# A group's head results on TensorE, moved between the first and the second turn of their step

### Which function is being tuned?

```python
qkv = x @ Wqkv + bqkv
q, k, v = jnp.split(qkv, 3, axis=-1)
scores = jnp.einsum('bhid,bhjd->bhij', q, k) * scale
scores = scores + alibi_causal_bias(s, NUM_HEADS)
attn = jax.nn.softmax(scores, axis=-1)
out = jnp.einsum('bhij,bhjd->bhid', attn, v)      # the heads' results
out = out.transpose(0, 2, 1, 3).reshape(b, s, NUM_HEADS * HEAD_SIZE)
return out @ Wo + bo
```

### Which lines change?

The matmuls of `av` stand behind turn 0 of the step, where they stood behind turn 2; turns 1 and 2 follow them. In steps without `av` the order is the same as before. No wait, no buffer and no instruction is added or taken away.

```diff
                     if LAG <= st < NH + LAG:
                         turn_probs(st - LAG, 0)
-                        turn_probs(st - LAG, 1)
-                    if LAG <= st < NH + LAG:
-                        turn_probs(st - LAG, 2)
                     if st in USE_AT:
                         g = USE_AT[st]
 ...
                         mm.then_inc(s_av, 1)
+                    if LAG <= st < NH + LAG:
+                        turn_probs(st - LAG, 1)
+                        turn_probs(st - LAG, 2)
                     for w, g, k in QK_AT.get(st, ()):
```

### What does the profiler show before the change?

The page is one execution under the profiler, slowest core; times in us unless marked ns, Lnnn a source line. Parts: engine busy times, 40 slices in busy tenths (PEclk is TensorE's granted clock), DMA queues, the critical chain, the costliest instruction groups (busy, mean ns, idle before and its releaser), DMA issues.

```text
span 1413.1 us, 18601 instructions
## 1 busy us (share of the span) xinstructions
PE 1357.1 (96%) x6792; PEld 1111.8 (79%) x6792; DVE 841.4 (60%) x1878; ACT 532.2 (38%) x1181; POOL 204.8 (14%) x220
## 2 busy tenths in 40 slices
PE   8989989999988699999999999999999999999997
PEld 5868877877866488888888888888888888888885
DVE  4866676676576578654565446547455556544555
ACT  3881882693594254231222123213123112212321
POOL 2451251142131155200000000000000000000000
PEclk9999999999999799999999999999999999999999
DMA  8832831842730344101102101011100110210100
GB/s 268 237 107 62 290 100 43 270 118 75 227 103 0 99 134 120 53 1 45 39 22 68 38 1 35 11 60 61 45 1 11 35 59 2 68 38 1 38 8 30
DMA packets 54299, 106.75 MB, mean 76 GB/s; under 512 B 6160, under 2 KB 15120, under 8 KB 52928
## 3 DMA queue, kind: packets, MB, share of 16 engines
q1 hardware_dynamic: 54208, 105.56, 24.3%
HBM read 73.99 MB, written 31.56 MB: 75 GB/s over the span
## 4 chain that ended last, share of the span: by engine, by line
PE 64%; DVE 1%; ACT 0%; DMA 0%; issue 0%; SPq 0%; POOLq 0%; POOL 0%; DVEq 0%
PE ring L1385 25%; PE acc L1456 24%; PE ring L1445 12%; PE ring L1409 1%; PE ring L1432 1%; PE acc L1502 1%; PE acc L1475 0%; DMA stage<-in_Wsu 0%; PE ring L1527 0%; DVE stats L1656 0%; DVE stage L1652 0%; DVE h_lo L1597 0%; DVE g_lo L1616 0%; DVE h L1610 0%; SPq L1241 0%
## 5 line engine op out<-in xcount | busy, mean ns | idle before, releaser
L1358 ACT ACTIVATE ring<-ring,b_sw 128x512 f32<-128x512 f32 x128 | 84.6, 662 | 375.7 <-PE ring L1445 375.7
L1610 DVE TENSOR_TENSOR h<-h,ring 128x512 f32<-128x512 f32 x128 | 87.5, 684 | 208.5 <-ACT ring L1358 208.4
L1385 PE MATMUL ring<-x_parts_hi,w_up_hi 128*128 128x512 f32 x512 | 201.7, 394 | 1.5 <-DVE w_up_lo L1568 0.9
L1385 PE MATMUL ring<-x_parts_hi,w_up_lo 128*128 128x512 f32 x512 | 200.0, 391 | 0.0
L1385 PE MATMUL ring<-x_parts_lo,w_up_hi 128*128 128x512 f32 x512 | 200.0, 391 | 0.0
L1344 ACT ACTIVATE h<-ring,b_up 128x512 f32<-128x512 f32 x128 | 88.2, 689 | 216.2 <-PE ring L1385 198.8
L905 DVE CUSTOM_DVE_ANT_0 a_probs<-a_s,a_dist 128x512 f32<-128x512 f32 (+3 forms) x256 | 110.2, 486 | 59.4 <-PE a_s L745 53.3
L547 ACT ACTIVATE a_probs<-a_probs,a_ntop 128x512 f32<-128x512 f32 (+3 forms) x256 | 140.2, 557 | 3.5 <-DVE a_ntop L905 3.5
L1596 DVE CAST h_hi<-h 128x512 fp32r<-128x512 f32 x128 | 54.5, 425 | 125.5 <-ACT h L1344 125.5
L1318 POOL TENSOR_SCALAR rstd<-mv 128x1 f32<-128x1 f32 x16 | 3.9, 245 | 815.2 <-DVE mv L1658 814.9
L1385 PEld LDWEIGHTS ring<-x_parts_hi,w_up_hi 128*128 128x128 f32 x512 | 96.5, 189 | 22.2 <-DVE w_up_lo L1568 1.7
(11 more groups left out here) (215 smaller groups left out, 2672.4 us busy)
## 6 DMA issues: line engine op xcount, KB each, us to landing
qk_parts<-a_nat SPq DMA_DIRECT2D x32, 512.0 KB, 4.3
a_stack_q<-qk_parts SPq DMA_DIRECT2D x48, 256.0 KB, 5.0
a_stack_k<-qk_parts SPq DMA_DIRECT2D x48, 256.0 KB, 7.0
wb<-expert_weights SPq DMA_DIRECT2D x48, 256.0 KB, 3.5
a_x<-in_x SPq DMA_DIRECT2D x4, 1024.0 KB, 9.2
x_rows<-a_x SPq DMA_DIRECT2D x16, 256.0 KB, 6.4
stage<-x_rows SPq DMA_DIRECT2D x16, 256.0 KB, 5.0
out_rows<-stage SPq DMA_DIRECT2D x16, 256.0 KB, 4.7
```

Of the source, the lines that this page charges most:

```text
L1358: act.activation(z[:], z[:], ACT.Silu, bias=b_sw[:, sw_of(u), m:m + 1]).then_inc(s_silu, 1)
L1385: mm = pe.matmul(bank(c, (f"h{m}", u))[:], w_up[a][:, u, k, m * P:(m + 1) * P], xt[b][:, k, :], start=(k == 0 and n == 0), stop=(k == KT - ...
L1610: dve.tensor_tensor(h[:, m, :], h[:, m, :], bank(c, (f"z{m}", u))[:], ALU.mult).then_inc(s_zread, 1)
```

### How fast was the old version?

| what | us |
|---|---|
| time, median of 3 | 1415.83 |
| the profiled execution, its own time | 1414.84 |
| its span | 1413.1 |
| PE (TensorE) busy over the span | 1357.1 |
| DVE (VectorE) busy | 841.4 |
| ACT (ScalarE) busy | 532.2 |
| POOL (GpSimd) busy | 204.8 |

### What did the forecast say?

TensorE and ScalarE were taken to set the pace by turns in the head steps, both over 92% busy. The sum was 1415.8 + 4 x 0.4 = 1417.4 us; the forecast given was 1417.2 us, range 1414.0 to 1421.0.

### Faster or slower?

Run time stayed within half a per cent, up by 0.15%.

The changed kernel takes 1417.98 us (median of 20 runs, 1416.63 to 1419.31) against 1415.61 us for the kernel before in the same runs (20, 1414.31 to 1417.72). The ratio is 1.0015, 95% interval 1.0009 to 1.0022: slower by 2.4 us, with 1.3 to 3.1 us inside the interval. The profiled execution took 1416.98 us.

A forecast was written before the change was run, and what follows sets the result against it.

The forecast's parts named there:

- What the results wait for: Steps 6, 10, 14: of the waits of `av`, only ScalarE's copy of `a_av` (line 572) ends later than those of the turns.
- Step 10 costs nothing: Step 10: a gap like step 14's, taken up one step on, where TensorE stood still 1.11 us for ScalarE's copy.
- Step 6 has no gap: Step 6: no idle time of TensorE expected in front of `av`.
- Step 14 has no slack: After step 14 ScalarE copies on the heels of TensorE's transposes (203.36 after 203.32); next scores come some 0.45 us later.
- The size: Whole kernel: about 0.4 us lost per sequence, 4 x 0.4 = 1.6 us.
- Sequence 4: Counted like the other three sequences, with a loss of about 0.4 us.
- The way to the other side: Earlier `av` moves VectorE's scaling and later spreads up: 0.3 us in each of 12 steps, 1412.2 us; faster by over 0.2%: 0.12.

### Why was the prediction right?

The main cause: with the matmuls of the heads' results right behind the first turn (the first portion of the transposed probabilities), TensorE waits for ScalarE's copy that empties their PSUM bank, a time that the second and third turn used to fill. In step 14 this wait is 0.46 us in sequences 1 to 3 and makes the step from head 14 to head 15 longer by 0.49 us (0.33 in sequence 4). With the new order in step 14 alone the kernel took 1417.91 us against 1415.64 us, the loss of the whole change (1417.98 against 1415.61 us).

- **What the results wait for.** The prediction named ScalarE's copy (line 572) as the one wait that ends later than those of the turns. The trace after names it eight times, 4.2 us in all. When a projection's copy on ScalarE was moved from step 12 to step 13 in sequences 1 to 3, so that the bank was empty before the first turn was over, the gap was gone there and the step from head 14 to 15 was 4.41 to 4.42 us with the new order and 4.45 us with the old. In all the kernel took 1417.02 us with the new order against 1417.40 us with the old. (The move itself costs both about 1 us: in the traces VectorE's cast of head results in sequence 1 then waits for GpSimd.) So the late second and third turn cost nothing that can be measured.
- **Step 10 costs nothing.** The prediction set a gap like that of step 14 against TensorE's stall of 1.11 us one step on. Measured: the gap is 0.68 us, larger than the 0.45 us expected, the stall goes down to 0.51 us, and the step from head 10 to 11 is as long as before. With the new order in steps 6 and 10 alone the kernel took 1415.27 us against 1415.64 us, no difference that can be measured.
- **Step 6 has no gap.** The prediction expected none, and in the trace after the results of step 6 start behind the first turn with no idle time for ScalarE's copy (in sequence 2 at 170.41 us).
- **Step 14 has no slack.** The prediction read it from ScalarE's copy in step 15, which follows the end of TensorE's transposes by 0.04 us. After the change ScalarE waits 0.57 us at that place. With five of the six matmuls of one product left out of step 14, about 1.2 us of TensorE's work, the gap of 0.46 us stayed and the step from head 14 to 15 was 4.27 to 4.28 us in either order. That shows the missing slack to be what makes the gap count there. The new order was still 1.0 us slower in all (1415.12 against 1414.14 us). In the traces of these two shortened kernels the delay comes back at step 17, where VectorE's cast waits for GpSimd, 0.47 us each in sequences 2 and 3; no run isolated this.
- **The size.** The sum was 4 x 0.4 = 1.6 us. The trace has 0.49 three times and 0.33 once, 1.8 us, of which 1.42 us is left at the last head, because the other steps of each sequence and the stretch behind it are together 0.03 to 0.14 us shorter. The medians differ by 2.4 us (1.3 to 3.1). The traces account for 1.4 us and, ahead of the first head, for 0.70 us where both kernels run the same instructions. What lies between 1.4 and 2.4 us is within the uncertainty of the times and was not settled. So the mechanism is shown, and the sum agrees with what the traces give to it; that the sum was 1.6 and not 1.4 or 1.8 us is partly luck, for it took 0.4 us for each sequence, where the loss was larger in three and smaller in the fourth.
- **Sequence 4** was taken to be like the others. Its step from head 14 to 15 was longer to begin with (4.62 us), and ends at the 4.95 us of the others. The idle time in front of the results is 0.19 us there, because the first turn comes about 0.1 us late from step 10 (with the new order in steps 6 and 10 alone this step is 4.74 us in place of 4.62); with the new order in step 14 alone the idle time is 0.32 us, and the step again 0.33 us longer.
- **The way to the other side.** The prediction's strongest rival was that results which end earlier let VectorE scale them earlier, worth 0.3 us in each of twelve steps. At most it is small: the new order in steps 6 and 10 alone brings head 15 of sequence 4 forward by 0.06 us in the traces, and a single trace cannot tell that from nothing.

### What carries over to other kernels?

A block of work moved forward in one engine's queue must be checked for its own last wait, not for those of the work it overtakes: what stood in front of it was filling that wait. Whether the new idle time counts is read one step further on: where the engine stood waiting for the other anyway it is free, where the other follows on its heels it is lost in full. An experiment that makes slack by taking work out also shifts what runs at the same time elsewhere: here, as the traces read, a wait of VectorE for GpSimd brought back about 1.0 us of the loss, so the step lengths said more than the total.

### What did the runs show of the hardware?

The Trainium skill, page "SBUF — State Buffer", section "SBUF: two separate sides", states that VectorE, in its two-port modes, and GpSimd share one pair of ports as an exclusive lock, that the first to start holds it for its whole instruction and that "the other fully blocks". These rows agree with it; the mode in which the cast runs is in no row.

The start of the kernel is not the same in every execution. TensorE's first matmuls of 128x512 stand 0.43 us apart, which is the pace of 512 columns at the lower of its two clock levels (1.2 GHz), and later ones 0.23 us apart, close to the higher level (2.4 GHz), though the profile puts the granted clock at 1.00 from 7 to 14 us in both kernels. In the trace of before the slow pace ends at about 10.7 us, in that of after at about 13.2 us, so that TensorE ran 21 and 17 matmuls from 7 to 14 us, where both have the same instructions. Over the eight traces it ends between 10.7 and 13.8 us; the two that end first (10.7 and 11.0) have the earliest first exponentials (36.17 and 35.97 us), and the one that ends last has the latest (37.60 us). In both traces TensorE was at work with short pauses before the pace rose, and what sets the moment no run shows. Differences of 1 to 2 us between kernels are therefore better read from step lengths than from the spans of single traces.
